# Contractions of 192 in passes of 128 and 64 rows, and another order of the period in a mixing block

**Profile.** The page is one execution under the profiler, slowest core; times in us unless marked ns, Lnnn a source line. Parts: engine busy times, 40 slices in busy tenths (PEclk is TensorE's granted clock), DMA queues, the critical chain, the costliest instruction groups (busy, mean ns, idle before and its releaser), DMA issues. The chain is left out here.

```text
span 990.6 us, 14471 instructions
## 1 busy us (share of the span) xinstructions
PE 734.9 (74%) x5186; PEld 572.7 (58%) x5187; DVE 671.0 (68%) x1180; ACT 445.4 (45%) x758; POOL 294.9 (30%) x233
## 2 busy tenths in 40 slices
PE   4948999999999999999617315640293499999990
PEld 3436676676766687776406204520193399999980
DVE  6898989897979794245397899879817622222225
ACT  2424545546565635244354875864350122222223
POOL 2313234240404130000072670000110266666650
PEclk8557999999999999999855555555555599999995
DMA  7100000000000000000000000000090012121217
GB/s 223 38 24 1 25 0 25 1 25 1 25 1 1 1 0 1 1 1 1 1 1 2 1 1 2 2 1 0 16 307 35 21 51 64 59 64 60 57 38 286
DMA packets 17428, 36.13 MB, mean 36 GB/s; under 512 B 4831, under 2 KB 11751, under 8 KB 17248
## 3 DMA queue, kind: packets, MB, share of 16 engines
q1 hardware_dynamic: 12096, 25.31, 8.1%
q0 software_dynamic: 5280, 10.14, 3.6%
HBM read 25.99 MB, written 10.13 MB: 36 GB/s over the span
## 5 line engine op out<-in xcount | busy, mean ns | idle before, releaser
L2200 ACT ACTIVATE xT<-PS 128x256 f32<-128x256 f32 x55 | 21.1, 384 | 154.2 <-PE PS L2146 154.2
L399 POOL TENSOR_TENSOR rs<-vp,neghalf 128x3 f32<-128x3 f32 x16 | 18.7, 1170 | 217.7 <-DVE vp L883 210.4
L2173 PE MATMUL PS<-W,hT 128*128 x440 | 80.6, 326 | 0.0
L2129 POOL DMA_INDIRECT y_rows<-yb,rows_to x55 | 64.6, 1174 | 51.2 <-DVE yb L2249 37.2
L2249 DVE COPY yb<-PS 128x192 f32<-128x192 f32 x55 | 19.7, 358 | 88.6 <-PE PS L2173 88.6
L2173 PEld LDWEIGHTS PS<-W,hT 128*128 128x128 f32 x440 | 70.2, 190 | 0.1
L572 PE MATMUL PS<-hT,wkf 96*128 96x384 f32 x192 | 66.0, 502 | 1.3 <-ACT hT L764 1.3
L2123 POOL DMA_INDIRECT xb<-x_rows,rows_from x55 | 54.0, 981 | 40.8 <-POOLq L1800 24.4
L541 PE MATMUL PS<-xf,w 96*128 96x384 f32 x192 | 63.9, 489 | 0.0
L1266 PE MATMUL PS<-KMX,Qi 32*48 32x96 bf16 x768 | 17.0, 274 | 61.2 <-ACT LA L1357 25.1
L2159 PE MATMUL PS<-xT,Wb 128*128 128x128 f32 x440 | 59.9, 280 | 0.0
(11 more groups left out here) (347 smaller groups left out, 1846.9 us busy)
## 6 DMA issues: line engine op xcount, KB each, us to landing
yk<-y_rows SPq DMA_DIRECT2D x8, 576.0 KB, 7.8
W<-in_w SPq DMA_DIRECT2D x1, 3072.0 KB, 20.4
LA<-in_patches SPq DMA_DIRECT2D x7, 384.0 KB, 3.2
x_rows<-X SPq DMA_DIRECT2D x4, 576.0 KB, 18.9
out_dram<-H SPq DMA_DIRECT2D x4, 576.0 KB, 4.0
hc<-in_text SPq DMA_DIRECT2D x8, 192.0 KB, 2.4
W<-in_w SPq DMA_DIRECT2D x2, 768.0 KB, 9.3
W<-in_w SPq DMA_DIRECT2D x2, 512.0 KB, 13.7
```

The source lines that it names most:

```text
L2129: gp.indirect_dma_start(Y_rows, bass.IndirectOffsetOnAxis(blocks["to"][:, b:b + 1], 0), yb[:, b % 2, :], None, bounds_check=2 * B * T - 1, ...
L2173: mm = pe.matmul(PS[:, 6 + par, 0:C], hT[:, par, m * P:(m + 1) * P], W2[:, bass.ds(e * 4 + m, 1), :].rearrange("p a n -> p (a n)"), start= ...
```

**Old kernel.**

- time, median of 3: 991.36 us (988.91 to 993.34)
- the profiled execution: 992.4 us, span 990.6 us
- busy: PE 734.9 us (74%), DVE 671.0 (68%), ACT 445.4 (45%), POOL 294.9 (30%)
- L572, raising pass of the mixing, x192: 66.0 us, mean 502 ns
- L541, raising pass of the expansion, x192: 63.9 us, mean 489 ns
- L592 and L553, lowering passes, x288 each: 50.3 and 48.4 us
- L478, keys, values, receptance, 128-column part, x96: 43.6 us, mean 583 ns

**Task.**

```python
# L0_attn: x is the layernorm of the joined tokens
h = _ln(x, ln1_w, ln1_b)
k = h @ Wk_a.T; v = h @ Wv_a.T; sr = sigmoid(h @ Wr_a.T)
y = bi_wkv(decay / Tn, first / Tn, k, v)     # two scans, forward and backward
x = x + sr * y @ Wo_a.T
h = _ln(x, ln2_w, ln2_b)
kf = square(relu(h @ Wk_f.T))                # 192 -> 768
x = x + sigmoid(h @ Wr_f.T) * (kf @ Wv_f.T)  # 768 -> 192
# L0_ffn: x is the layernorm of h
h = new_gelu(einsum('bte,he->bth', x, w_fc * C0) + b0)   # 192 -> 768
out = einsum('bth,eh->bte', h, w_proj * C1) + b1         # 768 -> 192
```

**Modification.** Each contraction of 192 becomes one pass of 128 rows and one of 64 rows. The transposes leave channels 0 to 127 in one slice and 64 to 191 in the other, so that the weights of even tiles take their full pass from the first and the 64 rows that are left from the lower half of the second, odd tiles the other way round; 64-row passes follow each other on alternating halves of the rows. Weights are loaded in more pieces to fit. The lists of the engines are put in another order: attention's output of group i+1 ends period i, and VectorE does the finish of the mixing, both norms and the placement ahead of the scans; the mixing's raising pass stands ahead of the expansion's, and the lowering passes go slice by slice as gelu and relu deliver them. The PSUM slots are given out anew. The diff, cut to its core:

```diff
-        wkf = sb("wkf", [HC, 2, HID])
...
+        wkf = sb("wkf", [P, HID + HID // 2])
...
+        def rest(odd):
+            return slice(0, 64) if odd else slice(64, P)
+        def wide(w, odd):
+            return w[:, 0:HID].rearrange("p (k e n) -> p k e n", e=2, n=P)[:, :, odd, :]
+        def narrow(w, odd):
+            return w[rest(odd), HID:HID + HID // 2].rearrange("p (k n) -> p k n", n=P)
...
-        K_SLOT, V_SLOT, R_SLOT, ATTN, MIX_TURN, FIRST_TURN = 0, 1, 2, 0, 0, 2
-        UP, GATE, DOWN, CLOSE = (2, 3, 0), 1, 3, 1
+        NL = 14
+        K_SLOT, V_SLOT, R_SLOT, ATTN, FIRST_TURN = 3, 2, 0, 0, 2
+        GATE, DOWN, CLOSE = 1, 3, 1
         QK_SLOTS, V4_SLOT = (3, 2), 1
         END, EARLY = NG - 1, NG - 2
 
         def opened(g):
-            return (2, 0, 3) if g == END else (1, 2, 3)
+            return (2, 0, 3) if g == END else (1, 2, 3) if g == EARLY else (1, 2, 0)
 
         def ffn_slot(g):
-            return 0 if g == END else 3
+            return 0 if g == END else 3 if g == EARLY else 2
+
+        def mix_slot(g):
+            return 0 if g == END else 1
+
+        def raised(g):
+            return (2, 3, 0) if g == END else (2, 0, 3)
...
+                def split(dst, src, ready):
+                    def columns(odd):
+                        return src.rearrange("p c (k e n) -> p c k e n", e=2, n=P)[:, :, :, odd, :]
+                    load(wide(dst, 0)[0:HC], columns(0)[:, 0], ready)
+                    load(wide(dst, 0)[HC:P], columns(0)[0:P - HC, 1], ready)
+                    load(wide(dst, 1)[0:P - HC], columns(1)[64:HC, 0], ready)
+                    load(wide(dst, 1)[P - HC:P], columns(1)[:, 1], ready)
+                    load(narrow(dst, 0), columns(0)[P - HC:HC, 1], ready)
+                    load(narrow(dst, 1), columns(1)[0:64, 0], ready)
...
-                            mm = pe.transpose(dst[0:HC, c, j * P:(j + 1) * P], src[:, j, c * HC:(c + 1) * HC],
-                                              ident[:, :])
+                            mm = pe.transpose(dst[:, c, j * P:(j + 1) * P], src[:, j, c * 64:c * 64 + P], ident[:, :])
                     mm.then_inc(s[turned], 1)
 
+                def third(bank, w, x, k, done):
+
+                    for m in range(3 * k, 3 * k + 3):
+                        pe.matmul(bank(m), w[:, m * P:(m + 1) * P], x[:, m % 2, :],
+                                  start=True, stop=False, skip_group_check=True)
+                    for m in range(3 * k, 3 * k + 3):
+                        r = rest(m % 2)
+                        pe.matmul(bank(m), w[r, HID + m // 2 * P:HID + (m // 2 + 1) * P], x[r, 1 - m % 2, :],
+                                  start=False, stop=True, skip_group_check=True).then_inc(s[done], 1)
...
+                    if g == 1:
+                        pe.wait_ge(s["k_in"], 2)
+                        pe.wait_ge(s["v_in"], 2)
+                    elif g >= 2:
+                        pe.wait_ge(s["h1"], g - 1)
+                    if g:
+                        pe.wait_ge(s["x1"], g)
...
+                    for w in range(3):
+                        pe.matmul(up(w), wkvr[:, w, 0:P], hT[:, w % 2, :], start=True, stop=False, skip_group_check=True)
+                    for w in range(3):
+                        r = rest(w % 2)
+                        pe.matmul(up(w), wkvr[r, 3 + w // 2, 0:P], hT[r, 1 - w % 2, :],
+                                  start=False, stop=True, skip_group_check=True)
+                    for w in range(3):
+                        for half in range(2):
+                            pe.matmul(low(w, half), wkvr[:, w, P:C], hT[:, w % 2, tokens(half)],
+                                      start=True, stop=False, skip_group_check=True)
+                    for w in range(3):
+                        r = rest(w % 2)
+                        for half in range(2):
+                            mm = pe.matmul(low(w, half), wkvr[r, 3 + w // 2, P:C], hT[r, 1 - w % 2, tokens(half)],
+                                           start=False, stop=True, skip_group_check=True)
+                        mm.then_inc(s["kvr"], 1)
...
+                    for j, (Y, r0, r1) in enumerate(((YP, 0, 8), (YX, 0, 4), (YX, 4, 8))):
+                        pe.matmul(to(j), flow(Y, r0, r1), wo[:, 0, :], start=j != 1, stop=False, skip_group_check=True)
+                    for j in (1, 2):
+                        r = slice(64 * (j - 1), 64 * j)
+                        pe.matmul(to(j), flow(YX, GB, ROWS)[r, :], wo[r, 1, :], start=False, stop=True,
...
                     if g < EARLY:
-                        pe.wait_ge(s["r_in"], g + 3)
-                        pe.wait_ge(s["v_in"], (g + 3) * 2)
+                        pe.wait_ge(s["gate"], g + 2)
+                        pe.wait_ge(s["relu0"], (g + 1) * HCH + 4)
...
-                        for c in range(2):
-                            mm = pe.matmul(slot(opened(g)[m // 2])[:, m % 2, 0:GT], w0[:, c, m * P:(m + 1) * P],
-                                           xf[:, c, :], start=c == 0, stop=c == 1)
-                        mm.then_inc(s["upf"], 1)
+                        third(lambda m: slot(opened(g)[m // 2])[:, m % 2, 0:GT], w0, xf, k, "upf")
...
                 def ffn_down(g):
-                    pe.wait_ge(s["gelu"], g * HCH + HCH)
...
+                    for m in range(HCH):
+                        pe.wait_ge(s["gelu"], g * HCH + max(m + 1, 2))
+                        for j in range(3):
                             mm = pe.matmul(slot(CLOSE)[:, j // 2, (j % 2) * 256:(j % 2) * 256 + C],
                                            gl[:, m, j * P:(j + 1) * P], w1[:, m, :],
-                                           start=m == 0, stop=m == HCH - 1)
+                                           start=m == 0 and j != 1, stop=m == HCH - 1, skip_group_check=True)
...
+                    if 2 <= g < END:
+                        pe.wait_ge(s["h2"], g - 1)
+                    turn(hx, slot(mix_slot(g)), "turned2")
...
-                        for c in range(2):
-                            mm = pe.matmul(slot(GATE)[:, j // 2, (j % 2) * 256:(j % 2) * 256 + C],
-                                           hT2[:, c, j * P:(j + 1) * P], wrf[:, c, :], start=c == 0, stop=c == 1)
+                    turns = ((0, 0), (2, 1), (1, 0))
+                    for j, odd in turns:
+                        pe.matmul(slot(GATE)[:, j // 2, (j % 2) * 256:(j % 2) * 256 + C],
+                                  hT2[:, odd, j * P:(j + 1) * P], wrf[:, odd, :], start=j != 1, stop=False,
+                                  skip_group_check=True)
+                    for j, odd in turns:
+                        r = rest(odd)
+                        mm = pe.matmul(slot(GATE)[:, j // 2, (j % 2) * 256:(j % 2) * 256 + C],
+                                       hT2[r, 1 - odd, j * P:(j + 1) * P], wrf[r, 1 - odd, :], start=False, stop=True,
+                                       skip_group_check=True)
...
                 def mix_down(g):
-                    pe.wait_ge(s["relu"], g * HCH + HCH)
-                    for j in range(3):
-                        for m in range(HCH):
+                    for m in range(HCH):
+                        pe.wait_ge(s["relu"], g * HCH + max(m + 1, 4))
+                        for j in range(3):
...
                 for i in range(-1, END):
                     keys_values_receptance(i + 1)
                     if 0 <= i and i + 2 < NG:
-                        pe.wait_ge(s["k_in"], (i + 2) * 2)
                         embed(i + 2)
+                    if 0 <= i:
+                        mix_turn(i)
+                        mix_up(i)
                     if 1 <= i:
                         ffn_turn(i - 1)
-                    if 0 <= i:
-                        if i + 2 == NG:
-                            pe.wait_ge(s["k_in"], NG * 2)
-                        attention(i)
-                    if 1 <= i:
                         ffn_up(i - 1)
-                    if 0 <= i:
-                        mix_turn(i)
-                    if 1 <= i:
                         ffn_down(i - 1)
-                    if 0 <= i:
-                        mix_up(i)
                     if i + 2 < NG:
                         first_turn(i + 2)
                     if 0 <= i:
                         mix_down(i)
-                attention(END)
+                    attention(i + 1)
...
+                    if 0 <= i:
+                        mix_turned(i)
+                        relu_squared(i)
+                        gates(i)
                     if 1 <= i:
                         ffn_turned(i - 1)
                     if 0 <= i:
                         decays(i + 1)
                         weights(i + 1)
+                    if 0 <= i and i + 2 < NG:
+                        first_norms(i + 2)
+                    if 0 <= i:
                         shares(i + 1)
                     if 1 <= i:
                         gelus(i - 1)
```

(161 more changed lines are left out.)

55 lines of the change are left out of this document (27 added, 28 removed).

**After the run.** The kernel now needs 6.0% more time.

The changed kernel takes 1051.37 us (median of 4, 1048.15 to 1053.88) against 992.35 us: 1.0597 times the time of the kernel before, 95% interval 1.055 to 1.0644. It is 6% slower. The profiled execution took 1053.3 us, its span is 1051.5 us.

What follows compares the result with a forecast made beforehand. TensorE was taken to set the pace from about 80 to 430 us. Seven periods near 42 us give 23 us, the drain some 4, early loads and first norms take back 6: 991 - 21 = 970 us, range 942 to 1005.

Steps and rivals of the forecast that it cites:

- the period near 42 us: Steady period, 45.27 us before: VectorE's own work plus its waits for power and TensorE, and TensorE's for gelu.
- VectorE's own work of 37.7 us: VectorE, one period: work unchanged, 45.27 us less 3.3, 1.9, 0.4 of small waits and 2.0 of one-off weight work.
- 36.8: TensorE, one period: the us it needs after the new passes save 6.8 us.
- 23 us back in the periods: Steady part: seven shorter periods give 23 us.
- 4 us in the drain: End of the kernel: a shorter drain gives some 4 us.
- 6 us for the start: Start of the kernel: more numerous early loads and the first norms take back 6 us.
- 64-row passes overlap: TensorE's contractions of 192: the change saves time only if paired 64-row passes on opposite halves overlap, which they do.
- The forecast's one half: Old attention output: four 64-row passes took 0.54 us where two full ones took 0.49.
- 6.0: TensorE's raising stage: 8.01 us falls to three quarters, by 2.0 us, its twin likewise.
- The clock: TensorE: new waits cost its clock, granted 0.80; 49 us a period, 1017 us in all; slower overall given 0.19.
- 1.9 us inside the second norm: VectorE's second norm: 2.83 us against 0.93 for the first, about 1.9 us put down to waiting for GpSimd's power.

**Why the prediction was wrong.**

970 us were forecast, 942 to 1005 as the range; 1051 were measured.

- **The step that failed** was the period near 42 us. It was formed as VectorE's own work of 37.7 us plus some waits, as if the engines' lists would overlap as before. The new order makes them one ring: attention's output, residual, keys, their copy, embedding, turn, raising pass, gate, the expansion's turn, exponentials, scans, products, attention's output. Measured, a period takes 51.4 us instead of 45.3. TensorE waits 8.0 us in it instead of 1.7, the halved clock costs 2.9 us more, and the new passes take off 3.0, so that TensorE's work is about 40.6 us at full clock, not 36.8. ScalarE's weights, for which the scans wait, come 26.8 us after the start of the keys instead of 13.2.
- **The other terms of the sum failed with it.** The forecast gave 23 us back in the periods and 4 us in the drain, and took 6 us for the start. Measured, the six full periods take 36.1 us more, the drain 7.1 us more, and the start 19.1 us more: the same ring delays the keys of group 1, which now stand behind attention's output of group 0 (64.0 us instead of 39.0).
- **The main cause of the slowdown is the new order of the period**, taken with the PSUM slots and waits that it brings. With the old contractions it takes 1082.4 us (ratio 1.091) by itself; with the old order the new contractions alone take 1001.0 us (1.009). The change has both, 1051.4 us (1.060). No run parts the lists from the slots and waits, and the lowering by slices was in both runs.
- Two exchanges of neighbours show what lies on the path. TensorE's turn put ahead of the embedding gave 15 us (1035.9 us), in part because the clock no longer fell behind attention's output. VectorE's scan put into its 4.8 us wait for the placement gave nothing (1050.4 us): the wait moved on to ScalarE's weights. The other links of the ring are read from the trace and weren't tested one by one.
- **That 64-row passes overlap was right, their gain was mis-sized.** Three of them, on alternating halves, take 1.49 us where three full ones take 2.13, that is 0.70 and not 0.5. The forecast's one half came from four 64 x 64 passes in the attention output before; those of the change are mostly 64 x 128. The full passes are no quicker than the old ones: six instructions take 2.13 us, and four times as many of the old ones took 8.01. So a raising stage fell from 8.0 to 7.3 us, not to 6.0. Each float32 product is two instructions on the same rows, and if only neighbours on opposite halves overlap, three products need four steps of six, 0.67; this explanation fits these three and wasn't tested. The Trainium skill, "TensorEngine Tiling (Array Packing)", section "Theoretical Speedup", gives up to 2 times for contractions of 64 or fewer; this trace shows 1.43 times.
- **A term was missing:** keys, values and receptance end together, so the keys come late. In the old order that cost VectorE 3.3 us a period and turned a gain into 1% loss, with TensorE's clock falling behind the norm that came late after it; with the keys finished first the kernel takes 981.6 us (0.989).
- **The clock**, named as the way to slower, did fall behind attention's output: keys, values and receptance took 7.9 us instead of 5.5 at full clock, and with attention's output itself it cost 2.9 us a period. With keys, values and receptance finished one after the other, and only receptance behind that wait, steady periods of 48.8 us ran at full clock, but the whole took 1047.0 us, the changed kernel's time within the noise, and lost some 2.4 us a period of overlap between 64-row passes. How much of the 2.9 us the kernel would win back stays open.
- The forecast put 1.9 us inside the second norm down to a wait for GpSimd's power. They were lost beside GpSimd's next instruction, a product; see the last section.

**What to carry to other kernels.**

Before an order is changed, follow one item of work through all engines until it returns to its start: the sum of that ring, handovers included, is a bound on the period, and moving one stage a step ahead can close a ring that was open. Results that are finished together are finished late: put the one that the longest chain waits for first, even where that costs some overlap. Here the three took 2.3 us longer on TensorE, and in the old order the kernel still went from 1001.0 to 981.6 us. Shorter passes alone gave nothing here as long as late keys held the period.

**What the runs showed of the hardware.**

In these traces VectorE's instructions are held up beside GpSimd's. GpSimd's product of the weights in the kernel before, and in the changed kernel:

```profile
208.42 2.26 POOL L425 TENSOR_TENSOR LA<-LA 128x1176 f32<-128x1176 f32 x1
```

```profile
301.74 2.27 POOL L468 TENSOR_TENSOR LA<-LA 128x1176 f32<-128x1176 f32 x1 [7.03 <-ACT LA L793]
```

Before, it fell on the second norm, which took 2.83 us instead of 0.93 and began at 208.55 us; GpSimd's power had ended at 208.45 us. After, it falls on the scan at 302.11: that takes 4.35 us and ends 2.45 us after GpSimd's product, as if it had only begun when that ended; undisturbed it takes 2.60. The first two products behind the scans take 1.68 and 1.86 us beside GpSimd's next instructions, against 0.75 before. So the time did not go with the new order; it moved onto the ring. The Trainium skill, "SBUF — State Buffer", section "SBUF: two separate sides", describes a port pair that these two engines lock for a whole instruction; the traces agree.
